# Embedding-interaction tower on one core: new order of the start-up transfers, first half's rows in three parts, third layer's weights issued in the second quad, and four early blocks split four to six

## The diff under test

The order of SyncE's first transfers is changed: `k1` comes ahead of `k0`, and the indices of quads 1 to 31 come last. The rows of the first half quad are loaded in three parts of two, two and three groups, each with its own semaphore, in place of one; ScalarE issues its three loads of that half after the last part of `k1` in place of the sixth; and VectorE adds the two parts of `k0` after the sixth part of `k1`'s low half. `k2` and three small vectors are issued in the loop over quads at n = 1, in place of right behind the first quad's diagonal. Blocks 2, 4, 6 and 8 give four chunks to ScalarE and GpSimd and six to VectorE, in place of five and five; AHEAD and GATHERS_AT are written so that they follow NA, and keep their values elsewhere.

```diff
+HALF_PARTS = (0, 2, 4, 7)
 NA = [5] * BLOCKS
+NA[2:10:2] = [4] * 4
 NA[BLOCKS - 2:] = [6, 7]
...
 AHEAD = [CHUNKS - n for n in ND]
-AHEAD[0:6] = 7, 6, 6, 6, 6, 6
+AHEAD[0] += 2
+for _b in range(1, 6):
+    AHEAD[_b] += 1
...
-GATHERS_AT = [min((QUADS - 2) * EACH, 3 + i // 2 + min(i // 10, EACH - 3)) for i in range(len(A_LIST) + 1)]
+_times = [b + a / NA[b] for b, a in A_LIST] + [BLOCKS]
+GATHERS_AT = [min((QUADS - 2) * EACH, 3 + int(_t * EACH / JB) + min(int(_t / 2), EACH - 3)) for _t in _times]
...
-        groups_in = [sem(f"groups_in{i}") for i in range(3)]
+        groups_in = [sem(f"groups_in{i}") for i in range(2)]
+        half_in = [sem(f"half_in{i}") for i in range(len(HALF_PARTS) - 1)]
...
-                if v != 0:
+                if v == 0:
+                    for first, end, landed in zip(HALF_PARTS, HALF_PARTS[1:], half_in):
+                        load_rows(sp, v, first, end, landed)
+                else:
                     load_rows(sp, v, FIRST, FIRST + 1, first_in[lane(v, 2)])
-                load_rows(sp, v, 0, GROUPS, groups_in[lane(v, 2)])
+                    load_rows(sp, v, 0, GROUPS, groups_in[lane(v, 2)])
...
-            sp.dma_start(ids_all[:, 1:QUADS, :], ids_of[:, 1:QUADS, :]).then_inc(ids_in, 16)
-            sp.dma_start(k0s[:], k0_first).then_inc(k0_in, 16)
-            sp.dma_start(k0b[:], k0_second).then_inc(k0_in, 16)
             for part in range(K1_PARTS):
                 cols = slice(part * 2 * QC, (part + 1) * 2 * QC)
                 sp.dma_start(k1_raw[:, cols], k1_t[:, cols]).then_inc(k1_in[part], 16)
+            sp.dma_start(k0s[:], k0_first).then_inc(k0_in, 16)
+            sp.dma_start(k0b[:], k0_second).then_inc(k0_in, 16)
+            sp.dma_start(ids_all[:, 1:QUADS, :], ids_of[:, 1:QUADS, :]).then_inc(ids_in, 16)
...
             place_diagonal(0)
-            sp.dma_start(k2[:], k2_t).then_inc(k2_in, 16)
-            sp.dma_start(w3s[:], w3).then_inc(late_in, 16)
-            sp.dma_start(b1s[:], b1).then_inc(late_in, 16)
-            sp.dma_start(b2s[:], b2).then_inc(late_in, 16)
             store(3)
             for n in range(QUADS):
...
                 if n + 3 < QUADS:
                     store(UNIT_OF_QUAD[n + 3])
+                if n == 1:
+
+                    sp.dma_start(k2[:], k2_t).then_inc(k2_in, 16)
+                    sp.dma_start(w3s[:], w3).then_inc(late_in, 16)
+                    sp.dma_start(b1s[:], b1).then_inc(late_in, 16)
+                    sp.dma_start(b2s[:], b2).then_inc(late_in, 16)
...
-                if part == CHUNKS // 2:
+                if part == CHUNKS - 1:
                     act.wait_ge(stored[lane(0, 2)], stored_count(0))
                     load_rows(act, 0, FIRST, FIRST + 1, first_in[lane(0, 2)])
...
+                if v == 0:
+                    if first in HALF_PARTS:
+                        dve.wait_ge(half_in[HALF_PARTS.index(first)], 16 * LOADS)
+                elif i == 0:
                     dve.wait_ge(groups_in[lane(v, 2)], loaded_count(v))
...
-            dve.wait_ge(k0_in, 32)
-            nc.vector.tensor_tensor(k0s[:], k0s[:], k0b[:], ALU.add).then_inc(k0_ready, 1)
             for part in range(CHUNKS):
...
+                if part == CHUNKS // 2:
+                    dve.wait_ge(k0_in, 32)
+                    nc.vector.tensor_tensor(k0s[:], k0s[:], k0b[:], ALU.add).then_inc(k0_ready, 1)
```

## What the kernel has to compute

```python
e = stack([tbl_m[ids[:, m]] for m in range(40)], axis=1)      # (1024, 40, 16): gathered embeddings
x, outputs = e, []
for k in (k0, k1, k2):                                        # 128x40x40, 128x128x40, 128x128x40
    x = einsum('bhd,bmd,ohm->bod', x, e, k)                   # (1024, 128, 16)
    outputs.append(sum(x, axis=-1))                           # (1024, 128)
h = concatenate([*outputs, dense_ctx], axis=1)                # (1024, 400)
h = maximum(h @ W_top1 + b_top1, 0)                           # 512
h = maximum(h @ W_top2 + b_top2, 0)                           # 256
y = h @ W_top3                                                # 1
```

## Baseline

| | |
|---|---|
| Time, median of three runs | 1332.97 us (1332.7 to 1337.54) |
| The profiled execution | 1336.19 us, its span 1334.4 us |
| TensorE busy | 1286.0 us, 96% of the span |
| VectorE, GpSimd, ScalarE busy | 1019.3, 972.7 and 833.1 us |
| TensorE's granted clock, mean | 0.993 of full speed |

### One profiled run, no edit

One profiled execution on the slowest core, in us unless ns is written; L12 is line 12 of the kernel. 1 busy time (PEld: TensorE's weight loads), 2 busy tenths in 40 slices (PEclk: granted clock), 3 DMA queues, 4 the chain that ended last, 5 costly groups with the idle time before them and its releaser, 6 DMA issues.

```text
span 1334.4 us, 20762 instructions
## 1 busy us (share of the span) xinstructions
PE 1286.0 (96%) x5482; PEld 966.8 (72%) x5482; DVE 1019.3 (76%) x2924; ACT 833.1 (62%) x2861; POOL 972.7 (73%) x846
## 2 busy tenths in 40 slices
PE   2999999999999999999999999999999999999988
PEld 1676777777777777777777777777777777777866
DVE  4777885888868886788858888688867888588853
ACT  3566664666656665666646666566756667466832
POOL 7778985888868886688858888688866888555710
PEclk9899999999999999999999999999999999999989
DMA  6623331333312223232213333122222322120000
GB/s 178 152 67 74 89 69 39 68 69 67 67 25 53 66 66 69 65 68 55 51 36 68 69 67 67 31 53 60 66 68 66 68 60 48 34 66 21 26 0 1
DMA packets 130114, 81.17 MB, mean 61 GB/s; under 512 B 91131, under 2 KB 98811, under 8 KB 129868
## 3 DMA queue, kind: packets, MB, share of 16 engines
q1 hardware_dynamic: 119606, 77.08, 23.7%
q0 software_dynamic: 10240, 2.64, 3.1%
q10 hardware_dynamic: 150, 0.12, 0.0%
HBM read 73.23 MB, written 3.94 MB: 58 GB/s over the span
## 4 chain that ended last, share of the span: by engine, by line
PE 92%; DMA 2%; POOL 2%; ACT 1%; DVE 1%; issue 1%; SPq 0%; POOLq 0%; DVEq 0%
PE x_ps L466 14%; PE y_act L487 11%; PE y_act L488 11%; PE y_act L489 11%; PE y_dve L487 10%; PE y_dve L488 10%; PE y_dve L489 10%; PE g_ps L508 6%; PE g_ps L498 5%; POOL partial L431 1%; DMA ebd<-ec 1%; ACT scaled L596 1%; PE g_ps L457 1%; POOL e L391 1%; DMA rotated<-e_half 1%
## 5 line engine op out<-in xcount | busy, mean ns | idle before, releaser
L596 ACT ACTIVATE scaled<-y_act,ec 128x128 f32<-128x128 f32 x2572 | 734.9, 372 | 401.3 <-PE y_act L489 395.1
L711 DVE SCALAR_TENSOR_TENSOR partial<-y_dve,ec,partial 128x128 f32<-128x128 f32 x2528 | 701.7, 342 | 253.4 <-PE y_dve L489 231.2
L431 POOL TENSOR_TENSOR partial<-partial,scaled 128x512 f32<-128x512 f32 x387 | 499.7, 1291 | 102.4 <-ACT scaled L596 78.1
L391 POOL DMA_INDIRECT e<-in_table,ids_all x320 | 306.2, 957 | 56.4 <-issue 23.3
L487 PE MATMUL y_act<-k1h,x1h 128*128 128x512 f32 x643 | 336.4, 523 | 1.8 <-issue 1.7
L487 PE MATMUL y_dve<-k1h,x1h 128*128 128x512 f32 x637 | 279.0, 438 | 2.2 <-DVE partial L711 1.2
L431 POOL TENSOR_TENSOR partial<-scaled 128x512 f32<-128x512 f32 x128 | 164.8, 1287 | 139.6 <-ACT scaled L596 132.0
L488 PE MATMUL y_act<-k1l,x1h 128*128 128x512 f32 x643 | 253.1, 394 | 0.0
L489 PE MATMUL y_act<-k1h,x1l 128*128 128x512 f32 x643 | 252.0, 392 | 0.0
L488 PE MATMUL y_dve<-k1l,x1h 128*128 128x512 f32 x637 | 249.4, 392 | 0.0
L489 PE MATMUL y_dve<-k1h,x1l 128*128 128x512 f32 x637 | 249.0, 391 | 0.0
(11 more groups left out here) (123 smaller groups left out, 548.3 us busy)
## 6 DMA issues: line engine op xcount, KB each, us to landing
rotated<-e_rows SPq DMA_DIRECT2D x93, 560.0 KB
rotated<-e_rows SPq DMA_DIRECT2D x93, 80.0 KB
e<-in_table,ids_all POOLq DMA_INDIRECT x320, 2.9
ebd<-ec SPq DMA_DIRECT2D x256, 10.0 KB
G<-in_k_t SPq DMA_DIRECT2D x5, 512.0 KB, 8.4
k<-in_k_t SPq DMA_DIRECT2D x1, 2560.0 KB, 17.5
e_rows<-e SPq DMA_DIRECT2D x31, 80.0 KB, 2.4
rotated<-e_half SPq DMA_DIRECT2D x6, 280.0 KB
```

The costliest lines, as they stand in the source:

```text
L391: pool.indirect_dma_start(e[n % 3][:, g * D:(g + 1) * D], None, table, bass.IndirectOffsetOnAxis(ap=ids_all[:, n, g:g + 1], axis=0))\
L431: nc.gpsimd.tensor_tensor(into, first, scaled[:, i % RING, :], ALU.add).then_inc(sum_step, 1)
L596: ins = nc.scalar.activation(scaled[:, i % RING, k * P:(k + 1) * P], y_act[i % YA][:, k * P:(k + 1) * P], ACT.Copy, scale=ec[n % 4][:, j, ...
L711: nc.vector.scalar_tensor_tensor(out=into, in0=y_dve[i % YD][:, k * P:(k + 1) * P], scalar=ec[n % 4][:, j, m:m + 1], in1=into if c else su ...
```

## On the chip

Change in run time: -0.32%.

The changed kernel takes 1329.55 us, the median of twelve runs (1328.88 to 1332.75), against 1333.55 us before (1332.02 to 1337.54): the ratio is 0.9968, 95% interval 0.996 to 0.9977. That is 4.0 us less by the medians and 4.3 us by the ratio. The forecast was 9 us less. The traced execution has a span of 1327.8 us.

The account below looks back on a forecast made before the run. TensorE was taken to set the time from the first layer-2 chunk on; diagonal wait 6.2, waits at 110 us 2 and start 1 sum to 9.2 us, so 1332.97 us becomes about 1324, range 1318.5 to 1330 us.

Parts of the forecast that it names:

- The wait for the diagonal's transfers: TensorE's 3.00 us wait at 57.07 us and 3.2 us lost to half clock go with k2 moved: 6.2 us less.
- k2 was expected on idle queues at about 93 us: k2's load moves to about 93 us, where queues are nearly idle; layer 3 first needs it near 200 us.
- TensorE's two waits at 110 us: TensorE stands 1.22 and 1.68 us behind VectorE, which waits for GpSimd's sums; four relieved blocks save 2 of 2.9 us.
- The new order of the first transfers: At the start, the first two groups of rows need not wait for the other five: 1 us less.
- The way to a slower kernel: Quad 1's rows some 3 us later, longer TensorE wait, half clock, VectorE waits: about 1341 us; slower by over 0.5% 0.06.
- That a gain in the first 115 us arrives at the end: TensorE sets the time from the first layer-2 chunk on, so its early gains or losses reach the end nearly whole.

## Afterwards

### Why the prediction was wrong in size

The time fell, as forecast, and was inside the range of 1318.5 to 1330 us, but by 4.3 us (ratio 0.9968, interval 0.996 to 0.9977) and not by 9; a change of less than 0.5% had been given a chance of 0.20. The main cause of the gain is the four early blocks (2, 4, 6 and 8) with four chunks on ScalarE and six on VectorE: alone they took the kernel from 1334.6 to 1331.61 us (ratio 0.998, 0.9969 to 0.999), and without them the rest of the change gave 1334.01 us against 1334.66 (ratio 0.9991, 0.9981 to 1.0002), which isn't clear of nothing.

- **The wait for the diagonal's transfers was counted as 6.2 us: wrong, and the step that failed.** The forecast took 3.00 us of idle TensorE and 3.2 us of half clock at 57 us from one trace, as if every execution had them, and expected both to go once k2's load was moved. With k2 alone moved the kernel took 1335.12 us, ratio 1.0003 (0.9994 to 1.0012), so the term was worth nothing. A second trace of the unchanged kernel shows 1.48 us of idle there and no half clock, and TensorE's matmul on the diagonal starts at 55.91 us; with k2 moved it starts at 55.90. The first trace was of an execution of 1336.19 us, 2.6 us above its kernel's median. At quad 2's scalars it was 4.11 us behind the second (85.79 against 81.68 us), 2.95 us of it from running at the half clock. The timed executions fit this: of 64 of the unchanged kernel 15 took more than 1336.14 us and 22 less than 1334.08, while the eleven with k2 moved all lie between these two: the longest times went, and the shortest too. That the longest times are those with the long wait is likely from the first trace, but not shown. Nor does moving k2 keep the half clock away when TensorE comes earlier: with the start's new order, k2 moved and five chunks kept, TensorE waited 1.88 us for the diagonal and the clock fell to 0.5 all the same.
- **k2 was expected on idle queues at about 93 us: wrong.** It was issued at 122.25 us in the changed kernel and at 126.06 with k2 alone moved, since it stands behind a store that waits for GpSimd's gathers, and just ahead of quad 4's rows. The first trace of the kernel before already had that store at 128.75 us. VectorE then waited 1.53 us for those rows and TensorE 1.12 us for VectorE (0.69 and 0.28 us in the changed kernel), and the stretch from quad 3's scalars to quad 4's took 1.43 us more than in both traces of the kernel before (in the changed kernel 0.55 us more than with the four blocks alone): what moving k2 cost. With k2 issued behind the rows instead, the kernel took 1333.78 us and these waits were 0.97 and 0.56 us. The Trainium skill, DMA: Bandwidth & Descriptors, section Queues, rings and completion order, has each engine consume the descriptors of an issuer's ring in order. The traces agree only in part: the rows behind k2 came late, but rows issued ahead of k2 came late as well, by the 0.97 us, and without k2 VectorE didn't wait for them. How the transfers hold each other up stays open.
- **TensorE's two waits at 110 us, behind VectorE and GpSimd's sums, 2 of 2.9 us counted: right.** The stretch between the scalars of quads 2 and 3 took 34.4 us in every trace with five chunks and a full clock, and 31.92 us in both with four: 2.5 us less. Ahead of it TensorE's wait for ScalarE near 82 us grew from 0.26 to 0.94 us, which takes 0.7 us back, so by the traces 1.8 us stay; the timed runs give 2.7. The waits were also a place where the clock could fall: in the second trace of the kernel before it was at 0.5 from 107.8 to 114.6 us, and that stretch took 37.3 us. That the rest of the 2.7 us comes from this is likely, but not shown. Seven of the eight executions with the four blocks alone had a mean clock of 0.996 or more, against 23 of 64 of the unchanged kernel.
- **The new order of the first transfers, 1 us counted: right in itself, but alone it didn't arrive.** Layer 2 began 0.97 us sooner in the changed kernel (30.65 against 31.62 us). With the start alone changed, the kernel took 1336.24 us, ratio 1.0009 (1.0 to 1.0018): the wait for the diagonal grew to 3.82 us and ended at 57.27 us, against 57.07 before. So with k2 in its old place the diagonal's transfers set the pace there. With k2 moved as well, the matmul on the diagonal started at 54.69 us in the changed kernel and at 54.53 with five chunks kept, 1.2 and 1.4 us sooner than with k2 alone moved (55.90). But the half clock took that lead in the second of these, and 0.7 us of it went to the wait for ScalarE in the first. Against the four blocks alone the changed kernel was 0.72 us ahead at quads 2 and 3 and 0.17 us at quad 4.
- **The way to a slower kernel, later rows of quad 1 and a longer wait for the diagonal: in part.** With the start alone changed, the store of quad 1's rows was issued 1.9 us later (35.82 against 33.92 us), not 3, and the wait was longer with the half clock behind it; but it ended only 0.2 us later than in the first trace of before. No row stands behind the 1341 us given for this case, and no execution of any kernel reached it (the slowest took 1338.62 us).
- **That a gain in the first 115 us arrives at the end: right.** The changed kernel's lead was 6.40 us at quad 4, and its span is 6.6 us shorter than in the first trace of before.

What stays open: the whole change gained 1.6 us more than the four blocks alone, but the two intervals overlap (0.996 to 0.9977 and 0.9969 to 0.999) and the spans of the two traces are alike (1327.8 and 1327.7 us), so that start and k2 together help is not shown. And a mean clock below 0.996 went with 2.2 us more in the unchanged kernel (1335.24 against 1333.06 us), but with nothing in the two kernels with k2 moved (1335.17 against 1335.03, and 1333.79 against 1333.6 us); the mean holds the end of the kernel too, where every trace has stretches below the full clock, between 1260 and 1290 us and again in the last microseconds, of varying length, and for the timed executions nothing tells these from an early one.

### What to carry to other kernels

Before a wait in a trace is priced, ask if that execution is a usual one: its own time against the median, and a second trace of the same program, cost less than a wrong term. A transfer that is moved away from a crowded place starts when its issuing engine comes to it, not where the queues look idle: read the issue rows around the new place and what the waits ahead of it hang on. And an engine that comes earlier to a wait for transfers gains only if the transfers land earlier too: here the start alone was waited out. A wait that has the same length in every trace, as here the one for GpSimd's sums (1.2 and 1.7 us in all six traces with five chunks), is the safer one to price.

### What the runs showed of the hardware

The half clock is not tied to a place in the program. The kernel before had it from 56.4 to 63.2 us, from within a wait of 3.00 us, in one execution. In another it had it from 107.8 to 114.6 us, from within the second of two waits of 1.21 and 1.69 us, and kept the full clock after 1.48 us of idle at 55 us. The first execution passed two waits of the same length, 1.22 and 1.68 us, at the full clock. With the start's new order, k2 moved and five chunks kept, a wait of 1.88 us that ended at 54.5 us was followed by the half clock from 55.4 to 58.8 us. The granted clock was 0.5 of 2.4 GHz, that is 1.2 GHz, for the stretch, and 1.0 before and after. The Trainium skill, TensorE: Matmul & The Clock Gate, section What's actually happening, says that "the default state is throttled, and activity releases the throttle"; the trace agrees, as in these traces the fall came behind idle time and the full clock came back under steady work.

A later start cost next to nothing where it took the place of a wait: with the four blocks alone changed, quad 1's scalars were transposed at 53.65 us, 1.24 us after the second trace of the kernel before, TensorE met no wait for the diagonal at all, and it came to quad 2's at 81.84 us, 0.16 us after.

SyncE's own issue can slow down: the eight small transfers of a diagonal took 5.06 us to issue at their fastest and 6.41 us once with k2 not near (at 67 us in the second trace of the kernel before), 6.42 to 6.79 us where k2 and the rows had been issued just ahead of them, and 13.32 us right behind k2 where that was issued at 130 us. What holds the issue up is not shown.
